# Router and scatter inside the delta-rule stage, routed units ahead of the shared expert, and the closing work beside the shared expert

## The edit

The hidden layer of the router and the gates of the delta rule become one matrix product that runs beside the first layer norm. Only the 8 squares that the first chunk needs are made ahead of the chain; the others, with a Sqrt for each chunk, go into the chunk before the one that needs them. The top-2 choice and the slots become thirteen pieces of VectorE work in chunks 0 to 2, the scatter goes into chunks 3 to 6 on GpSimd, and the first routed expert's weights are loaded and split in chunk 7. Stages b and close are gone. The units run routed first (23), then shared (8); every unit's rows are now loaded and turned. The gathers, the weighted sum, Silu, residual, second layer norm and the closing transposes of a block run beside the shared units behind it, the last block's behind the last unit. Cut to its core:

```diff
+def chunk_pairs(n, j):
+    a = 4 * (n - 3)
+    return ((a, a + 1), (a + 2,), (a + 3,))[j] if 3 <= n < 7 else ()
...
+    def reload(*pairs):
+        for q in pairs:
+            if q < 16:
+                e.wait_ge(s_sct[q % 3], 64 * (q // 3))
+                e.dma_start(rows[q % 3][:], xrow[:, 2 * q:2 * q + 2, :]).then_inc(s_rows[q % 3], 16)
...
     for n in range(NSEQ):
+        if n == 2:
+            for q in range(3):
+                e.wait_ge(s_row, 16 * 8)
+                e.dma_start(rows[q][:], xrow[:, 2 * q:2 * q + 2, :]).then_inc(s_rows[q], 16)
...
+            v = bass.ds(e.snap(rsx, min_val=1, max_val=8), 1)
+            e.dma_start(fview[0], w1a[v].rearrange("a (k p) e -> p (a k) e", p=P)).then_inc(s_w0, 16)
...
                 e.dma_start(craw[:], fch[q + 1]).then_inc(s_craw, 16)
+            for u in range(3 * q, min(3 * q + 3, NU)):
+                e.dma_start(xg[u * 512:(u + 1) * 512, :].rearrange("(a p) d -> p a d", p=P),
+                            zt[:].rearrange("p (a m) -> p a m", a=1).to_broadcast([P, 4, D])).then_inc(s_xgz, 16)
+            if 3 <= n < 7 and q % 3:
+                reload(*((4 * n - 9,), (4 * n - 8, 4 * n - 7))[q % 3 - 1])
+        if n == NSEQ - 1:
+            for i in range(3):
...
+    def scatter(pairs):
+        for q in pairs:
+            if q == 0:
+                e.wait_ge(*r_dve.at("sl2"))
+                e.wait_ge(s_xgz, 16 * NU)
+            e.wait_ge(s_rows[q % 3], 16 * (q // 3 + 1))
+            for k in range(2):
+                for s_ in (sl1, sl2):
+                    e.indirect_dma_start(xg[:, :], off(s_, 2 * q + k), rows[q % 3][:, k, :], None).then_inc(s_sct[q % 3], 16)
...
             e.tensor_tensor(clo[:], craw[:], chi[:].bitcast(F32), ALU.subtract).then_inc(s_clo, 1)
+            scatter(chunk_pairs(n, c % 3))
         if n + 1 < NSEQ:
             front(n + 1)
+    for m in range(2):
+        e.wait_ge(s_w0h, m + 1)
+        e.tensor_tensor(WB[0][2 * m + 1][:], fview[m], WB[0][2 * m][:].bitcast(F32), ALU.subtract).then_inc(s_w0l, 1)
...
+    def route(q):
...
+            for n in range(16 * q - 32, 16 * q - 16):
+                e.max(top8[:, n, :], gt[:, n, :]).then_inc(R, 1)
+        elif q in (4, 5):
+            e.wait_ge(*r_dve.at(f"top{NT - 1}"))
...
+    PART = {(0, 2): 1, (0, 3): 2, (0, 4): 3, (0, 5): 4, (0, 6): 5, (1, 1): 6, (1, 4): 7, (1, 5): 8, (1, 6): 9,
+            (2, 1): 10, (2, 2): 11, (2, 3): 12, (2, 4): 13}
...
                     e.tensor_tensor(W["DT"][:], four(gbank("T6", n, h)), W["DT"][:], ALU.add).then_inc(g_dve[h].sem, 1)
+            if l == 6 and n + 1 < NSEQ:
+                e.wait_ge(s_rnq, n + 1)
+                e.tensor_scalar(rn[:, n + 1:NT:8, :], rn[:, n + 1:NT:8, :], 1e-12, None, ALU.max).then_inc(a_rn.sem, 1)
+                e.wait_ge(*a_rn.at("max", n))
+                e.reciprocal(rn[:, n + 1:NT:8, :], rn[:, n + 1:NT:8, :]).then_inc(a_rn.sem, 1)
...
+            if (n, l) in PART:
+                route(PART[n, l])
...
+    def squares(tiles):
+        for n in tiles:
+            for h in range(2):
+                if nsq[0]:
+                    e.wait_ge(s_sq, nsq[0])
+                e.activation(sq[:], XS[:, n, h * P:(h + 1) * P], ACT.Square, accum_out=rn[:, n, h:h + 1]).then_inc(s_sq, 1)
+                nsq[0] += 1
...
+    def hidden(blk):
...
+        e.activation(hr[blk % 2][0:64, :], pb[3 + blk % 2][0:64, :], ACT.Relu, bias=r1b[:, 0:1]).then_inc(s_relu, 1)
+        e.activation(hr[blk % 2][64:68, :], pb[3 + blk % 2][64:68, :], ACT.Copy).then_inc(s_gcp, 1)
...
+        if q:
+            hidden(q - 1)
+        if q % 2 == 0:
+            squares((4 * q,))
+    e.wait_ge(s_sq, 8)
+    e.activation(rn0, rn0, ACT.Sqrt).then_inc(a_act.sem, 1)
+    hidden(7)
+    e.wait_ge(s_r2, NB)
     e.activation(sm["e"][:], bv[:, :, 0:2], ACT.Exp, scale=-1.0).then_inc(a_act.sem, 1)
     e.wait_ge(*a_dve.at("l1"))
...
+                squares((n + 1 + 8 * (l - 1),))
+            if n + 1 < NSEQ and l == 5:
+                e.wait_ge(s_sq, 8 * n + 16)
+                e.activation(rn[:, n + 1:NT:8, :], rn[:, n + 1:NT:8, :], ACT.Sqrt).then_inc(s_rnq, 1)
+            if n == 1 and l == 2:
...
+            if n == NSEQ - 1 and l in (5, 6):
+                e.wait_ge(s_w0, 32)
+                e.activation(WB[0][2 * l - 10][:], fview[l - 5], ACT.Copy).then_inc(s_w0h, 1)
...
+    def logits(blk):
+        e.wait_ge(s_relu, blk + 1)
+        e.wait_ge(s_gcp, blk + 1)
+        for n in range(blk * 4, blk * 4 + 4):
+            t = e.matmul(pb[5][:, n * 12:n * 12 + 12], hr[blk % 2][:, (n % 4) * P:(n % 4 + 1) * P], r2x[:], start=True, stop=True)
+        t.then_inc(s_r2, 1)
...
+        if p % 2 == 1 and p >= 3:
+            hidden(p // 2 - 1)
+            if p >= 5:
+                logits(p // 2 - 2)
+    hidden(7)
...
     rkT(0)
+    logits(7)
+    e.wait_ge(*a_dve.at("g1"))
+    e.matmul(pb[6][:, 0:64], utri[:], sm["g"][:].rearrange("p n h -> p (n h)"), start=True, stop=True)
+    e.matmul(pb[6][:, 64:128], ones[:], sm["g"][:].rearrange("p n h -> p (n h)"), start=True, stop=True).then_inc(a_pe.sem, 1)
+    e.wait_ge(s_const, 26)
...
+    u, it = divmod(q, 8)
+    if it in (5, 6) and u + 1 < NUN:
+        return [("t", u + 1, it - 5)]
+    if it == 7 and 0 <= u - NU - 1 < NB - 1:
+        return [("x", u - NU - 1, 0)]
+    if it == 0 and 0 <= u - NU - 2 < NB - 1:
+        return [("x", u - NU - 2, 1)]
...
+    def unit_rows(u):
+        src = xg[u * 512:(u + 1) * 512, :].rearrange("(a p) d -> p a d", p=P) if u < NU else xrow[:, 4 * (u - NU):4 * (u - NU) + 4, :]
+        e.dma_start(TM[u % 2][:], src).then_inc(s_tm[u % 2], 16)
...
+        if 0 <= k < NB:
+            if k >= 2:
+                e.wait_ge(f_x2, k - 1)
+            e.dma_start(xr[k % 2][0][:], xv[:, 4 * k:4 * k + 4, :]).then_inc(s_xr[k % 2], 16)
+            e.dma_start(xr[k % 2][1][:], sd[:, 4 * k:4 * k + 4, :]).then_inc(s_xr[k % 2], 16)
+        k = u - NU - 2
+        if 0 <= k < NB:
+            e.wait_ge(f_x2, k + 1)
+            e.dma_start(x2d[:, 4 * k:4 * k + 4, :], ACC[k % 3][:]).then_inc(s_x2, 16)
...
+def pool_units(e):
     e.wait_ge(s_yo[0], 16 * len(range(0, NU, 2)))
     e.wait_ge(s_yo[1], 16 * len(range(1, NU, 2)))
...
+    for n in range(NT):
+        i, m = n % NG, n - NG
+        if m >= 0:
+            e.wait_ge(f_add, 8 * (m // 4) + 4 + m % 4 + 1)
+        e.indirect_dma_start(GA[i][0][:], None, yg[:, :], off(sl1, n)).then_inc(s_ga[n // 4 % 3], 16)
+        e.indirect_dma_start(GA[i][1][:], None, yg[:, :], off(sl2, n)).then_inc(s_ga[n // 4 % 3], 16)
...
+    def rows_high(u, c):
...
+            e.wait_ge(s_h, 8 * (u - 1))
+        e.activation(XTH[u % 2][:, c, :], wbank("t", u, c)[:], ACT.Copy).then_inc(s_xth, 1)
...
+    def silu(k):
+        e.wait_ge(s_yoc, 2 * (NU + k) + 2)
+        e.activation(ACC[k % 3][:], ACC[k % 3][:], ACT.Silu).then_inc(f_silu, 1)
+    def root(k):
+        e.wait_ge(f_var, k + 1)
+        e.activation(rstd[:, 4 * k:4 * k + 4], rstd[:, 4 * k:4 * k + 4], ACT.Sqrt).then_inc(f_std, 1)
+    def closed(k, c):
+        e.wait_ge(f_tp, 2 * k + c + 1)
+        if k >= 2:
+            e.wait_ge(s_xnd[k % 2], 16 * (k // 2))
+        e.activation(xt[k % 2][:, c, :], wbank("x", k, c)[:], ACT.Copy).then_inc(f_xt, 1)
...
+        k = u - NU - 1
+        if 0 <= k < NB - 1 and it == 2:
+            silu(k)
+        if 0 <= k < NB - 1 and it == 5:
+            root(k)
...
+    def weighted(k, second):
+        if not second:
+            e.wait_ge(s_ga[k % 3], 128 * (k // 3 + 1))
...
+        for j in range(4):
+            n = 4 * k + j
+            if second:
+                e.wait_ge(f_add, 8 * k + j + 1)
+            e.scalar_tensor_tensor(out=ACC[k % 3][:, j, :], in0=GA[n % NG][second][:], scalar=(p1, p2)[second][:, n:n + 1],
+                                   in1=ACC[k % 3][:, j, :] if second else B2U[1][:, 0, :], op0=ALU.mult, op1=ALU.add).then_inc(f_add, 1)
...
+    def residual(k):
...
+        e.tensor_tensor(A[:], A[:], xr[k % 2][1][:], ALU.mult).then_inc(f_mul, 1)
+        e.wait_ge(f_mul, k + 1)
+        e.tensor_tensor(A[:], A[:], xr[k % 2][0][:], ALU.add).then_inc(f_x2, 1)
...
+    def normal(k):
...
+            e.wait_ge(f_tp, 2 * k - 2)
+        for j in range(4):
+            n = 4 * k + j
+            e.tensor_scalar(xo[k % 2][:, j, :], ACC[k % 3][:, j, :], mv[:, n, 0:1], rstd[:, n:n + 1], ALU.subtract, ALU.mult).then_inc(f_nrm, 1)
...
-        route(e, q)
-    out(len(units) - 1)
+        if u1 < NUN and it in (5, 6):
+            low_rows(u1, it - 5)
+        k = u - NU - 1
+        if 0 <= k + 1 < NB and it == 7:
+            weighted(k + 1, 0)
+        if 0 <= k < NB - 1 and it == 0:
+            weighted(k, 1)
+        if it == LAG - 1 and u:
+            out(u - 1)
+        if 0 <= k < NB - 1:
+            if it == 3:
+                residual(k)
+            if it == 4:
+                moments2(k)
+            if it == 6:
+                normal(k)
...
+    def rows_turned(u, c):
```

(140 more changed lines are left out.)

812 lines of the change are left out of this document (309 added, 503 removed).

## The computation

```python
x = L0_attn_out                                  # (4, 1024, 256): 4096 rows
xn = layernorm(x)
s = delta_rule(xn, ...)                          # recurrent over chunks, 2 heads of 128
g = silu(moe(xn, ...))
x = x + s * g
xn = layernorm(x)
s = mamba(xn, ...); g = silu(ternary_ffn(xn, ...))
return x + s * g

def moe(xf):
    logits = relu(xf @ Wr1 + br1) @ Wr2 + br2
    tg, ti = top_k(softmax(logits), 2)
    tg = softmax(tg / 2)
    out = silu(xf @ Ws1 + bs1) @ Ws2 + bs2       # shared expert, all rows
    for e in range(8):                           # routed experts
        h = silu(xf @ We1[e] + be1[e]) @ We2[e] + be2[e]
        out = out + sum(tg * (ti == e), -1)[:, None] * h
    return out
```

## Where the time went without the edit

| | us |
|---|---|
| median of three | 2989.64 (2988.72 to 2991.18) |
| the profiled execution | 2989.95, span 2988.1 |
| TensorE busy | 2635.0, 88% of the span |
| VectorE, ScalarE, GpSimd busy | 2109.8, 1640.1, 1191.9 |

### Profiler output for the unedited kernel

One profiled execution on the slowest core, in us unless ns is written; L12 is line 12 of the kernel. 1 busy time (PEld: TensorE's weight loads), 2 busy tenths in 40 slices (PEclk: granted clock), 3 DMA queues, 4 the chain that ended last, 5 costly groups with the idle time before them and its releaser, 6 DMA issues.

```text
span 2988.1 us, 37962 instructions
## 1 busy us (share of the span) xinstructions
PE 2635.0 (88%) x13266; PEld 2001.3 (67%) x13266; DVE 2109.8 (71%) x2927; ACT 1640.1 (55%) x2724; POOL 1191.9 (40%) x719
## 2 busy tenths in 40 slices
PE   5999998999999999714797988979879889798898
PEld 5999996899999999612464655646546555465455
DVE  4767675525666566484688788898888887777877
ACT  5344442544444444343766666766566755666564
POOL 1323230070000000170565656656546555565565
PEclk7999998999999999956898999999989999899999
DMA  8222321033433443273453544545445444444353
GB/s 288 86 108 91 114 96 68 15 136 126 141 133 133 154 155 133 97 262 112 142 170 127 170 144 154 176 135 176 149 134 167 149 145 156 140 161 148 129 171 125
DMA packets 221115, 419.53 MB, mean 140 GB/s; under 512 B 24929, under 2 KB 105441, under 8 KB 220913
## 3 DMA queue, kind: packets, MB, share of 16 engines
q1 hardware_dynamic: 214768, 400.11, 40.5%
q0 software_dynamic: 6144, 16.79, 1.5%
HBM read 339.75 MB, written 77.07 MB: 139 GB/s over the span
## 4 chain that ended last, share of the span: by engine, by line
PE 28%; DVE 9%; issue 8%; ACT 7%; POOL 2%; POOLq 0%; DVEq 0%; ACTq 0%
PE pb L1740 9%; PE pb L1821 6%; PE pb L1816 5%; DVE pb L1593 3%; DVE UU L1597 2%; PE pb L1769 2%; DVE xs L1562 1%; POOL UU L1523 1%; PE pb L1784 1%; ACT pb L1682 1%; ACT L1682 1%; PE pb L1752 1%; PE pb L1842 1%; PE pb L1764 1%; PE pb L1798 1%
## 5 line engine op out<-in xcount | busy, mean ns | idle before, releaser
L1523 POOL TENSOR_TENSOR UU<-dx,BB 128x1024 f32<-128x1024 f32 x256 | 618.8, 2423 | 527.1 <-PE pb L1740 522.9
L1740 PE MATMUL pb<-UU,ident 128*128 128x512 f32 x1024 | 499.0, 619 | 3.3 <-DVE UU L1597 3.3
L1682 ACT ACTIVATE pb<-dt,al 128x512 f32<-128x512 f32 x512 | 348.0, 689 | 153.5 <-DVE UU L1597 145.4
L1034 DVE TENSOR_TENSOR HL<-HF,HH 128x512 fp32r<-128x512 f32 x248 | 171.4, 691 | 311.0 <-ACT HH L1002 311.0
L1593 DVE TENSOR_TENSOR_SCAN pb<-pb,hs,UU 128x512 f32<-128x512 f32 x256 | 314.9, 1276 | 69.9 <-issue 56.4
L1740 PEld LDWEIGHTS pb<-UU,ident 128*128 128x128 f32 x1024 | 198.4, 198 | 226.1 <-issue 192.9
L1593 DVE TENSOR_TENSOR_SCAN pb<-pb,UU 128x512 f32<-128x512 f32 x256 | 299.3, 1215 | 66.9 <-ACT pb L1682 59.2
L1816 PE MATMUL pb<-HAh,WH 128*128 128x512 f32 x1024 | 316.4, 448 | 24.5 <-ACT HAh L1716 11.7
L1597 DVE TENSOR_TENSOR UU<-pb,CC 128x512 f32<-128x512 f32 x512 | 324.5, 675 | 0.0
L1109 PE MATMUL pb<-W2h,HH 128*128 128x256 f32 x992 | 282.5, 285 | 1.1 <-DVE HL L1034 1.1
L1816 PEld LDWEIGHTS pb<-HAh,WH 128*128 128x128 f32 x1024 | 195.7, 192 | 128.6 <-issue 70.6
(11 more groups left out here) (286 smaller groups left out, 5266.5 us busy)
## 6 DMA issues: line engine op xcount, KB each, us to landing
WH<-fhd SPq DMA_DIRECT2D x176, 512.0 KB, 3.4
BB<-bcd SPq DMA_DIRECT2D x256, 256.0 KB, 4.7
CC<-bcd SPq DMA_DIRECT2D x256, 256.0 KB, 4.8
raw<-in_w1a SPq DMA_DIRECT2D x24, 1024.0 KB, 5.2
raw<-in_w2a SPq DMA_DIRECT2D x24, 1024.0 KB, 7.5
xg<-zt SPq DMA_DIRECT2D x23, 512.0 KB, 6.9
TM<-xg SPq DMA_DIRECT2D x23, 512.0 KB, 7.9
yg<-YO SPq DMA_DIRECT2D x23, 512.0 KB, 3.6
```

The source lines that it names most:

```text
L1034: e.tensor_tensor(HH[q % 4][1][:], HF[q % 2][:], HH[q % 4][0][:].bitcast(F32), ALU.subtract).then_inc(s_hl, 1)
L1523: e.tensor_tensor(ubuf(n)[:], dx[:, 2 * p:2 * p + 2, :], BB[n % 4][:].rearrange("p (a m) -> p a m", a=1).to_broadcast([P, 2, 512]), ALU.mu ...
L1682: e.activation(abank(n, c)[:], dt[:, 2 * p + c, :], ACT.Exp, scale=al1[:, 2 * p + c, s:s + 1]).then_inc(c_a.sem, 1)
L1740: t = e.matmul(pb[3 + c][:], ident[:], ubuf(n)[:, c, :], start=(s == 0), stop=(s == 15))
```

## Expected

TensorE sets the pace and loses time at the seams: gains of 148 us less costs of 54 (22 in the delta rule) make 94 less, so 2896 us, between 2868 and 2928.

## On the chip

New time over old: 0.9655, so faster.

| | us | ratio to before, 95% interval |
|---|---|---|
| before | 2989.64 (2988.72 to 2991.18) | |
| after | 2886.49 (2884.32 to 2888.86) | 0.9655 [0.9638, 0.9671] |

The change made the kernel 103 us faster; the forecast was 2896 us, 94 less. The profiled execution of the kernel after took 2888.86 us, its span is 2887.0 us (before: 2988.1), and the mean granted TensorE clock rose from 0.939 to 0.956 of full speed.

What follows compares the result with a forecast made beforehand.

Steps and rivals of the forecast that it cites:

- The three stretches: Seams where TensorE loses time: gains of 24 us (front), 30 (delta rule to units) and 94 (close), together 148.
- The delta rule: 22 forecast: Delta rule: thirteen router pieces on VectorE, a Sqrt table change per chunk and scatter delaying GpSimd's splits cost 22 us.
- The 15 us for added transposes: TensorE's queue: 64 more transposes for the shared rows and 64 closing ones cost 15 us.
- The 10 us for a first weighted sum that waits for its gathers: Units: gathers start only when the last routed unit is stored, so VectorE waits at the first weighted sum, some 10 us.
- The 7 us for table changes: Shared units: Sqrt between Silu costs ScalarE a table change in each, some 7 us.
- The strongest way to the other side: Four chunks: ScalarE's copies wait behind scatter, reloads and weight conversion in in-order queues; 50 us each doubled, about 3095 us.

## Looking back

### Why the prediction was right, and where its terms were off

The main cause: before the change TensorE stood in three stretches while other engines worked alone, ahead of the first chunk, between the delta rule and the units, and behind the units. The change lays that work beside stages in which TensorE is busy, which takes 23.3, 32.9 and 97.9 us out, 154 together; it costs 14.1 us in the delta rule and 37.8 in the units. The end stretch was shown by putting the closing work alone behind the units again: it then took 109.5 us by itself and the kernel 2958.0 us instead of 2886.5. The front was shown by putting the 64 squares alone ahead of the first chunk again: TensorE stood 24.12 us and the kernel took 22.4 us more. That the squares would have been enough without the early gates is not shown: before the change TensorE was busy with the gates' small matmuls until 58.06 us, and ScalarE with the squares until 62.38. The middle stretch, the router's, was read from the two traces alone (37.9 us before, 5.0 after) and not tried by itself.

Point by point:

- **The three stretches.** The prediction took 24, 30 and 94 us for them and the traces show 23.3, 32.9 and 97.9. At the end 15 us were expected to remain and 10.9 did: the last block's chain from the last product to the last transpose. At the front the way was another than thought: the norms are used 31 us sooner (41.96 instead of 72.99), but then TensorE stands 5.83 us for the gates (11.69 us before), so that the first product of the chunk loop comes 23.3 us sooner.
- **The delta rule: 22 forecast, 14.1 measured.** The prediction charged router pieces on VectorE, a table change of ScalarE in every chunk and a scatter on GpSimd. Only the first three chunks, which have the router's pieces, grow by more than half a microsecond: 55.3, 56.8 and 54.7 us against 50.7, 51.4 and 51.4, 13.3 together. The chunks with scatter, squares and the square root's table but no pieces take 51.7 to 51.8 us, 0.3 to 0.4 more; scatter and table changes are what the forecast priced too high. With the searches of the first chunk doubled that chunk took 8.1 us more. With the 23 stores that fill the slots with zeros moved ahead of the chunks, the first three took 165.6 us, as in a kernel with these stores beside them. With the squares taken out of the chunks the first three were still 53.7, 56.0 and 53.0 us: 9.3 us of the growth stay without the squares, and 3 to 4 go with them (kernels alike in these chunks take 165.6 to 166.7 us for the three). That the 9.3 us are VectorE's pieces is inferred from the doubled searches; no run took the pieces out. The timeline of the kernel after shows how a piece costs: here the index searches stand ahead of the row scaling that the next chunk's transposes want.

```profile
102.25 0.09 DVE L516 MATCH_VALUE_LOAD idx<-top,gt 128x8 f32 x1
...
104.36 0.15 DVE L516 FIND_INDEX8 idx<-top,gt 128x8 uint32<-128x8 f32 x1
104.44 1.27 DVE L408 TENSOR_TENSOR rk<-XS,rn 128x512 f32<-128x512 f32 x2
105.16 1.26 PE L788 MATMUL pb<-ident,rk 128*128 128x128 f32 x8 [2.05 <-DVE rk L408]
```

The searches take 2.19 us (102.25 to 104.44), and TensorE stands 2.05 us for the scaled rows behind them: a piece costs its own length where it stands ahead of what the next product needs.

- **The units: 32 forecast, 37.8 measured, by other parts than forecast; that the total is near is luck.** The 15 us for added transposes were nearly right: two kernels give 16.7 for this part. With the closing work alone put behind the units these took 728.6 us, 9.5 more than before: a shared unit, whose rows are now turned too, takes 23.43 us instead of 22.56, and a routed one 23.43 instead of 23.33. With the closing work beside the shared units, but its transposes one step later in TensorE's order (a unit has eight steps), they took 735.8 us, another 7.2. The 10 us for a first weighted sum that waits for its gathers were wrong: the gathers start at 1039.91, 12 us into the first shared unit, the first weighted sum runs at 1052.29 without a wait of VectorE, and TensorE shows no wait there. The 7 us for table changes stand where 21.1 were lost: TensorE stood 17.8 us at the closing transposes of seven shared units, and it was busy 4.5 us longer, with the granted clock at 0.51 to 0.56 in the 3.4 us behind three of these waits. With the square root's table change taken out the waits fell from 2.55 to 1.1 us each (the kernel took 2872.3 us); with the transposes one step later, and the table changes left in, all but one of 0.9 us went, and the kernel took 2864.5 us, 22 less. So what was missed is the place: TensorE reached the transpose before VectorE, held up by the late Silu, had normalised the block, and the products behind the transpose, whose operands were ready, had to wait with it. By the Trainium skill (page "TensorE: Matmul & The Clock Gate", section "Step-by-step: what each phase is for") matmuls stay in program order and only weight loads are pulled ahead. The trace agrees: the products that followed ran at 1187.86, only behind the transpose that had stood for 2.55 us.
- **The strongest way to the other side**, four chunks doubled to 100 us each because scatter, reloads and weight conversions share in-order queues, didn't come about: the four chunks that carry the scatter took 51.7 to 51.8 us.

The delta rule cost 8 us less than forecast, the units 6 more, the three stretches gave 6 more, and the second layer with its seam cost 1: so the time is 7 us below the forecast sum. The mechanism, TensorE's standing at three seams, was right; of the prices, those of the scatter, the gathers and the table changes were not.

What stays open: the second layer differs by up to 3.6 us between kernels that are alike in it, which was not traced to a cause. The first chunk differs too, 52.6 to 55.3 us in kernels alike in it, and the second the other way, 58.2 to 56.8; this goes with the granted clock. In the kernel after it reads 0.51 from 60 to 67 us and 1.00 from 100 to 107; in the kernel with the zero stores moved it reads 1.00 and 0.76 there. Why it fell at one place and not at the other is not shown.

### What to carry to other kernels

Where the engine that sets the pace stands at the seams of stages, work of the other engines belongs beside a stage in which it is busy; what that costs is to be looked for in the few places where it stands ahead of something that the pacing engine needs next, and not in the busy shares. On an engine that keeps its order, work that hangs on a long chain through other engines should stand at least one step behind the point at which that chain can end: one step was worth 22 us here. Small pieces on a helping engine cost about their own length when they are put ahead of the next product's operand.

### What the runs showed of the hardware

In a shared unit, two table loads around one square root took ScalarE from 1180.35 to 1183.16, 2.81 us with the square root's 0.21 in between, and each load took 1.28 us; the function behind it started 1.29 us after the load had started, and the first load started 0.02 us behind the end of the copy before it, at 1180.33. By the Trainium skill (page "ScalarE: Activation LUTs", section "What ACT_TABLE_LOAD costs") a load takes about 1283 ns, and about 1380 ns of draining come on top, 2.66 us for each switch. The trace agrees with the load's 1.28 us; a drain beside it doesn't show in these rows, where two switches and the square root together took 2.81 us, and the measurement decides. What TensorE lost by the pair in waits was 1.5 us per shared unit.

A search for the indices of the eight largest in a row of 8 values took VectorE 0.14 us from one to the next (16 in 2.19 us, each with the load of its values), so the 32 of the first chunk are 4.4 us, an estimate from these rows.

The granted clock read 0.54, 0.56 and 0.51 in the 3.4 us from 1077, 1105 and 1241 us, which is near the lower of its two levels (1.2 of 2.4 GHz), each time less than 1 us behind the end of a wait of TensorE of 2.3 to 2.6 us. Behind four other waits of 2.6 us it read 1.00, and where the waits were gone it read 1.00 through the shared units. What the falls cost is the difference of TensorE's busy time for the same units, 739.2 against 734.7 us: here the waits cost more than their own length.
